# The last pair of heads of an attention kernel: rounding of the attention rows and of the projection weights in smaller pieces, output jobs from tile 7, and the first head's division by the row sums at tile 7 of the next pair

## The chip, the cores and the metric

The kernel runs on all 8 cores of one Trainium2 chip. Each core works on one of 8 images, with no traffic between cores. The metric is the device time of one execution in microseconds, that of the slowest core; lower is better.

## The reference

```python
def _gn(v, G=32, eps=1e-5):            # group norm over (H, W, C/G)
    ...
    return ((g - m) / jnp.sqrt(s + eps)).reshape(v.shape)
# x: (8, 32, 32, 768); 12 heads of 64; N = 1024 positions per image
qkv = jnp.einsum('bnc,cd->bnd', x.reshape(B, N, C), qkv_w) + qkv_b
q = _apply_rope_cat(q, rope)
k = _apply_rope_cat(k, rope)
attn = jnp.einsum('bhqd,bhkd->bhqk', q * SCALE, k)
attn = jax.nn.softmax(attn, axis=-1)
out = jnp.einsum('bhqk,bhkd->bhqd', attn, v)
...
return jnp.einsum('bhwc,cd->bhwd', out, proj_w) + proj_b
# and at the end
x = x + _L0_conv_ref(_gn(x), ...)
```

## The kernel before

Everything is held channel-major: 128 channels by 1024 positions. A float32 product is made of three products of rounded parts: high by high, high by low and low by high, where the high part is the value rounded to the fast float32 format and the low part is what that leaves over. So each operand is rounded once by ScalarE (ACT) and subtracted once by VectorE (DVE) or GpSimd (POOL).

The 12 heads run in 6 pairs (`PAIRS`, p = 0 to 5, the last is `LAST`). A pair has 4 units: head 0 with queries 0 to 511, head 0 with queries 512 to 1023, then head 1 likewise. A unit has 8 tiles of 128 keys, so a pair has 32 tiles, i = 0 to 31. For each tile, TensorE (PE) makes the scores two tiles ahead (`scores`, 2 matmuls into one of three `st` banks), and multiplies the exponentials by the values (`values`, one matmul into `u1` from `p_hi`, one into `u2` from `p_lo`). ACT takes the exponential twice (`exps`, L620 and L621), DVE subtracts to get `p_lo` (`p_low`, L813). POOL adds up the exponentials of a unit (`add_up`, L529, L534), folds them (L542) and makes the low part of the sum (`split_sum`, L547). PE also makes products from which DVE takes row maxima (`maximum`, L834), through two `by` banks.

At the end of a unit DVE writes the undivided rows into `att` (`unit_sum`, L846, L848). The divisors go through DRAM (`sums_to_columns`, `reciprocals`, `spread_reciprocals`), and POOL multiplies (`normalise`, L558, two operations of 64 x 512 for one head). The table `NORMALISE` sets the tile at which POOL does that: head 1 of the pair before at tile 22, head 0 of the pair itself at tile 31.

In pairs 0 to 4, PE fills each tile with the projections of the next pair. The last pair has no next one. There PE fills with the output projection of the first four pairs' channels, 12 output jobs (6 blocks of channels by 2 halves of queries). One job is 12 products, 6 in one tile and 6 in the next, into the single bank `bx`. DVE then empties the bank, adding bias and the residual `x` (`out_part`, L873), into one of six `res` buffers, and only then may PE start the next job. Products 0 to 5 of a job need the weights and the attended rows of pairs 0 and 1, products 6 to 11 those of pairs 2 and 3.

The operands of these jobs are made in the last pair too. The projection weights `wp` come in 6 blocks: ACT makes the high part (L769, 128 x 768) and POOL the low part (L580, into `xn_lo`), by the table `WP_SPLIT`. The rows `att` of pair t are rounded by ACT (`split_att`, L690) and subtracted by DVE (`att_low`, L865; both of its inputs are in SBUF), by the table `ATT_SPLIT`, both halves of queries in one go. `GIVE_WAY` lists tiles at which POOL waits for DVE to have done so many of these subtractions. Each engine runs its instructions in the order in which they are written; a wait holds everything behind it. Within a tile, DVE's order is `unit_sum`, maxima, `p_low`, `att_low`, `out_part`. POOL's is `split_sum`, the wait of `GIVE_WAY`, `add_up` (at odd tiles), weights, `normalise`.

Of the kernel before, what the change touches and what calls it, by code (L numbers as in the profile page):

```python
# [77 lines left out]
NORMALISE = {22: -1, 31: 1}  # L78
# [100 lines left out]
def build(nc, xT, wqkv, bqkv, ropeT, wp, bp, out):  # L179
# [12 lines left out]
    with ExitStack() as ctx:  # L192
# [145 lines left out]
        def _(sp):  # L338
# [75 lines left out]
            for p in range(PAIRS):  # L414
# [6 lines left out]
                if nxt:  # L421
                    if p:
                        load_w("k", e)
                    load_w("v", e)
                else:
                    for t in range(len(wp_raw), CT):
# [3 lines left out]
                    sp.wait_ge(wplo_done, len(wp_raw))  # L430
                    for c in range(2):
                        sp.dma_start(res[c], res_v[c]).then_inc(res_load[c], 16)
                if p:
                    sums_to_columns(p * UNITS - 1)
                if nxt:
                    for half in range(HALVES):
                        rotate(e, "q", half)
                else:
                    for c in range(2, CT):
                        if c == 2:  # L440
                            sp.wait_ge(x_done, X_AT["tr", LAST, 1] + 1)
                        elif c == 3:
                            for h in range(2):
                                sp.wait_ge(set_load[h]["q"], PAIRS * SET["q"])
                                sp.wait_ge(kb_load[h], PAIRS * 16)
                        elif c == 5:
                            sp.wait_ge(wplo_done, CT)
                        sp.dma_start(res[c], res_v[c]).then_inc(res_load[c], 16)
# [147 lines left out]
        def _(act):  # L596
# [137 lines left out]
            for p in range(PAIRS):  # L734
                e, nxt, made, turned_v = p + 1, p < LAST, evacuations(p), transposes(p)
                splits = SPLIT_W if p else FIRST_SPLIT_W
                for i in range(TILES):
# [25 lines left out]
                    if p == LAST:  # L763
# [21 lines left out]
            split_att(LAST, [0])  # L785
# [1 line left out]
            split_att(LAST, [1])

        @block.vector
        def _(dve):  # L790
# [71 lines left out]
            def att_low(t, halves=range(HALVES)):  # L862
                for half in halves:
                    dve.wait_ge(atthi_done, 2 * t + half + 1)
                    v.tensor_tensor(att_lo(t, half), att[:, t, half * Q:half * Q + Q], att_hi(t, half),  # L865
                                    ALU.subtract).then_inc(attlo_done, 1)
# [64 lines left out]
            for p in range(PAIRS):  # L931
                e, nxt, turned_v = p + 1, p < LAST, transposes(p)
                splits = SPLIT_W if p else FIRST_SPLIT_W
                for i in range(TILES):
# [330 lines left out]
```

## Time and profile before

| what | value |
|---|---|
| device time, median of 3 runs (lowest to highest) | 522.62 us (522.29 to 524.79) |
| device time of the profiled execution | 524.28 us |
| span of its slowest core (core 4), first to last instruction | 522.5 us |
| spans of the 8 cores | 517.4 to 522.5 us |
| PE busy in the span | 484.8 us (93%) |
| DVE, ACT, POOL busy | 413.6, 348.8, 361.1 us |

The profiled execution is one execution; 1.8 us of its 524.28 lie outside the span of the slowest core. PE is the engine that is busiest throughout. Its lowest share is near four fifths of the span, where the last pair begins (at about 412 us).

### The profile page before, as it was taken

How to read it: one execution, taken by the hardware profiler on the slowest of the kernel's cores; microseconds unless marked ns; L12 is line 12 of the kernel's file. 1: busy time of each engine (PE TensorE's matmuls, PEld its weight loads, DVE VectorE, ACT ScalarE, POOL GpSimd, SP SyncE). 2: the span in 40 equal slices, each digit the busy share in tenths (PEclk: the TensorE clock that was granted, in tenths of full speed). 3: DMA queues.
4: the chain of work that ended last, by engine and by line, in shares of the span. 5: the costliest groups of instructions: out<-in, count | busy, mean ns of one | idle time of the engine just before them, and what ended most of it. 6: DMA issues, size and time to landing. Idle time of an engine off the chain costs nothing.

```text
span 522.5 us, 7063 instructions; the slowest of 8 cores (517.4 to 522.5 us)
## 1 busy us (share of the span) xinstructions
PE 484.8 (93%) x2104; PEld 374.0 (72%) x2104; DVE 413.6 (79%) x625; ACT 348.8 (67%) x606; POOL 361.1 (69%) x273
## 2 busy tenths in 40 slices
PE   0899999989999999999999999999999886999997
PEld 0678578666887777887778878678777554878785
DVE  4676679988788988779888897997798799674665
ACT  0443368878778687877787687878778885554630
POOL 6000049987759998688998599995989987535610
PEclk9999999999999999999999999999999978999999
DMA  8726620330622335214315226162136445100006
GB/s 199 213 64 162 157 72 31 82 82 21 153 72 71 85 78 114 84 45 122 72 45 129 72 72 135 28 151 62 53 81 184 91 115 197 62 1 1 21 12 241
DMA packets 24229, 48.72 MB, mean 93 GB/s; under 512 B 9344, under 2 KB 9344, under 8 KB 24192
## 3 DMA queue, kind: packets, MB, share of 16 engines
q1 hardware_dynamic: 24192, 48.28, 36.2%
q8 instruction: 17, 0.28, 0.2%
q14 instruction: 20, 0.16, 0.1%
HBM read 19.80 MB, written 3.19 MB: 44 GB/s over the span
## 4 chain that ended last, share of the span: by engine, by line
PE 62%; DVE 12%; ACT 9%; issue 8%; POOL 5%; DMA 3%; SPq 1%; ACTq 0%; DVEq 0%; POOLq 0%
PE bx L1006 14%; PE bx L1024 7%; PE by L1111 6%; PE u L1087 6%; PE st L1068 5%; PE u L1081 5%; PE st L1069 5%; DVE maxes L834 3%; PE st L1006 3%; DMA att<-xT 2%; ACT st L621 2%; DVE p_lo L813 2%; ACT p_hi L620 2%; PE by L1117 2%; PE st L1024 2%
## 5 line engine op out<-in xcount | busy, mean ns | idle before, releaser
L620 ACT ACTIVATE p_hi<-st 128x512 fp32r<-128x512 f32 x192 | 114.8, 598 | 81.0 <-PE st L1069 78.4
L813 DVE TENSOR_TENSOR p_lo<-st,p_hi 128x512 fp32r<-128x512 f32 x192 | 130.6, 682 | 25.1 <-ACT st L621 24.6
L834 DVE TENSOR_REDUCE maxes<-by 128x1 f32<-128x512 f32 x192 | 124.5, 682 | 23.8 <-PE by L1111 23.6
L534 POOL TENSOR_TENSOR acc<-acc,p_hi 128x512 f32<-128x512 f32 x92 | 126.6, 1397 | 20.3 <-ACT p_hi L620 14.3
L621 ACT ACTIVATE st<-st 128x512 f32<-128x512 f32 x192 | 114.4, 596 | 0.0
L529 POOL TENSOR_TENSOR acc<-p_hi 128x512 f32<-128x512 f32 x46 | 64.5, 1424 | 48.8 <-ACT p_hi L620 47.6
L1087 PE MATMUL u<-p_lo,vs 128*128 128x512 f32 x192 | 78.6, 409 | 4.2 <-DVE p_lo L813 2.3
L1081 PE MATMUL u<-p_hi,vs 128*128 128x512 f32 x192 | 77.9, 405 | 2.0 <-issue 1.9
L1068 PE MATMUL st<-qa,ka 128*128 128x512 f32 x192 | 76.4, 398 | 2.6 <-ACT qb L658 2.6
L1069 PE MATMUL st<-qb,kb 128*128 128x512 f32 x192 | 75.8, 395 | 0.0
L1111 PE MATMUL by<-ka,qa 128*128 128x512 f32 x184 | 65.3, 410 | 5.4 <-DVE maxes L834 4.9
L1006 PE MATMUL bx<-xn_hi,w_hi 128*128 128x512 f32 x174 | 68.5, 393 | 0.2 <-DVE w_lo L802 0.2
L1006 PE MATMUL bx<-xn_lo,w_hi 128*128 128x512 f32 x174 | 68.3, 393 | 0.0
L1006 PE MATMUL bx<-xn_hi,w_lo 128*128 128x512 f32 x174 | 68.3, 392 | 0.0
L1087 PEld LDWEIGHTS u<-p_lo,vs 128*128 128x128 f32 x192 | 36.7, 191 | 18.5 <-DVE p_lo L813 6.9
L1111 PEld LDWEIGHTS by<-ka,qa 128*128 128x128 f32 x184 | 35.0, 190 | 20.7 <-DVE maxes L834 13.1
L547 POOL TENSOR_TENSOR sum_lo<-acc_sum,sum_hi 128x512 fp32r<-128x512 f32 x23 | 30.7, 1334 | 23.5 <-ACT sum_hi L686 23.2
L1068 PEld LDWEIGHTS st<-qa,ka 128*128 128x128 f32 x192 | 36.5, 190 | 11.8 <-issue 4.7
L1081 PEld LDWEIGHTS u<-p_hi,vs 128*128 128x128 f32 x192 | 36.6, 191 | 10.5 <-issue 4.3
L1069 PEld LDWEIGHTS st<-qb,kb 128*128 128x128 f32 x192 | 36.5, 190 | 8.2
L1006 PEld LDWEIGHTS bx<-xn_hi,w_hi 128*128 128x128 f32 x174 | 32.7, 188 | 8.5 <-ACT raw_k L634 0.7
L1006 PEld LDWEIGHTS bx<-xn_hi,w_lo 128*128 128x128 f32 x174 | 32.7, 188 | 7.2
(215 smaller groups left out, 804.0 us busy)
## 6 DMA issues: line engine op xcount, KB each, us to landing
w_raw<-wqkv SPq DMA_DIRECT2D x16, 384.0 KB, 3.3
ka<-k_hi SPq DMA_DIRECT2D x24, 256.0 KB, 4.6
att<-xT SPq DMA_DIRECT2D x6, 512.0 KB, 10.2
rot<-raw_q SPq DMA_DIRECT2D x48, 64.0 KB, 2.0
qa<-q_hi SPq DMA_DIRECT2D x12, 256.0 KB, 3.0
qb<-q_hi SPq DMA_DIRECT2D x12, 256.0 KB, 3.7
qa<-raw_q SPq DMA_DIRECT2D x12, 256.0 KB, 4.3
kb<-raw_k SPq DMA_DIRECT2D x12, 256.0 KB, 4.4
```

The lines of the kernel that those rows point to most:

```text
L529: m = g.tensor_tensor(acc[:, j], p_hi[:, j], p_hi[:, 2 + j], ALU.add)
L534: m = g.tensor_tensor(acc[:, j], acc[:, j], p_hi[:, 2 * r + j], ALU.add)
L620: a.activation(p_hi[:, k], st[:, n % ST], ACT.Exp, scale=SCALE).then_inc(hi_done, 1)
L621: a.activation(st[:, n % ST], st[:, n % ST], ACT.Exp, scale=SCALE).then_inc(exp_done, 1)
L813: v.tensor_tensor(p_lo[:, n % (KT // 2)], st[:, n % ST], p_hi[:, i % KT], ALU.subtract).then_inc(lo_done, 1)
L834: v.tensor_reduce(maxes[:, i // 2, i % 2:i % 2 + 1], by[:, bank], AX.X, ALU.max, negate=True).then_inc(y_free[bank], 1)
L1006: return t_.matmul(bank, wt[:, t * P:t * P + P], xt[:, t * N + half * Q:t * N + half * Q + Q], start=i == 0, stop=i == PROD - 1)
L1068: t_.matmul(st[:, n % ST], ka[h][:, key], qa[h][:, qs], start=True, stop=False)
L1069: t_.matmul(st[:, n % ST], kb[h][:, key], qb[h][:, qs], start=False, stop=True).then_inc(st_done, 1)
L1081: t_.matmul(u1[:], vs[h][:, k, 0:2 * D], p_hi[:, k], start=k == 0, stop=k == KT - 1)
L1087: t_.matmul(u2[:], vs[h][:, k, D:3 * D], p_lo[:, n % (KT // 2)], start=k == 0, stop=k == KT - 1).then_inc(pv_done, 1)
L1111: m = t_.matmul(by[:, bank], queries[:, qt * P:qt * P + P], keys[:, kh * Q:kh * Q + Q], start=True, stop=True)
```

## The change

The rounding of the attended rows for pairs 0 to 3 is cut into single halves of queries: all of half 0 in tiles 3 to 7, all of half 1 in tiles 9 to 16 (`ATT_HIGH` for ACT, `ATT_LOW` for DVE, one tile later). The output jobs are reordered, six for half 0 first, and start at tile 7 in place of 6. Each now ends in an even tile. Weights are rounded one block at a time, at tiles 0, 1, 3, 5, 9 and 11. `GIVE_WAY` is rewritten to fit. Head 0's division moves from tile 31 to tile 7 of the next pair; in the last pair it stays behind the last tile. The loads of the residual go to other buffers in another order.

```diff
-NORMALISE = {22: -1, 31: 1}
+NORMALISE = {7: -3, 22: -1}
...
-OUT_JOBS = [(n // HALVES, n % HALVES, 0, OUT_PAIRS) for n in range(CT * HALVES)]
+OUT_JOBS = [(n % CT, n // CT, 0, OUT_PAIRS) for n in range(CT * HALVES)]
-OUT_FIRST, OUT_PRODUCTS = 6, 3 * OUT_PAIRS
+OUT_FIRST, OUT_PRODUCTS = 7, 3 * OUT_PAIRS
...
-GIVE_WAY = {1: 1, 3: 2, 5: 3, 7: 4}
-WP_SPLIT = {0: (0, 1), 2: (2, 3), 8: (4, 5)}
+WP_SPLIT = {0: 0, 1: 1, 3: 2, 5: 3, 9: 4, 11: 5}
 ATT_LATE = TILES // 2 + 10
-ATT_SPLIT = {1: (0,), 3: (1,), 4: (2,), 6: (3,), ATT_LATE: (LAST - 1,)}
+ATT_HIGH = {3: (0, 0), 4: (1, 0), 5: (2, 0), 6: (3, 0), 9: (0, 1), 11: (1, 1), 13: (2, 1), 15: (3, 1)}
+ATT_LOW = {4: (0, 0), 5: (1, 0), 6: (2, 0), 7: (3, 0), 10: (0, 1), 12: (1, 1), 14: (2, 1), 16: (3, 1)}
+GIVE_WAY = {5: 1, 7: 3, 9: 4, 11: 5, 13: 6, 15: 7, 17: 8}
+def att_at(t, half):
+    return half * OUT_PAIRS + t if t < OUT_PAIRS else HALVES * t + half
...
-        res = [sin2[:], cos2[:], raw["v"][:], raw["q"][:], raw["k"][:], rot[:]]
+        res = [raw["v"][:], raw["q"][:], raw["k"][:], sin2[:], cos2[:], rot[:]]
...
-                        pool.wait_ge(attlo_done, 2 * GIVE_WAY[i])
+                        pool.wait_ge(attlo_done, GIVE_WAY[i])
...
+                    if i in NORMALISE and p:
+                        if i == 22:
+                            pool.wait_ge(fold_done, p * UNITS + 3)
+                        normalise(p * UNITS + NORMALISE[i])
                     if nxt:
                         for job in ROPE.get(i, ()):
                             rope(e, *job)
...
+            normalise(LAST_UNIT - 2)
             normalise(LAST_UNIT - 1)
...
-                        pe.wait_ge(attlo_done, 2 * (job[2] + i // 3) + job[1] + 1)
+                        pe.wait_ge(attlo_done, att_at(job[2] + i // 3, job[1]) + 1)
```

POOL, from the end of pair 4 to tile 8 of the last pair. Before (L558 is the division, L580 the low part of one block of weights):

```order
L558 TENSOR_TENSOR att<-att,recip_b 64x512 x2
L580 TENSOR_TENSOR xn_lo<-w_raw,xn_hi 128x768
L580 TENSOR_TENSOR xn_lo<-rot,xn_hi 128x768
L547 TENSOR_TENSOR sum_lo<-acc_sum,sum_hi 128x512
L529 TENSOR_TENSOR acc<-p_hi 128x512 x2
L580 TENSOR_TENSOR xn_lo<-sin,xn_hi 128x768
L580 TENSOR_TENSOR xn_lo<-cos,xn_hi 128x768
L534 TENSOR_TENSOR acc<-acc,p_hi 128x512 x4
L542 TENSOR_TENSOR acc_sum<-acc 128x512
```

The same stretch in the changed kernel, whose lines have moved down by two (L582 is what L580 was, L560 what L558 was):

```order
L582 TENSOR_TENSOR xn_lo<-w_raw,xn_hi 128x768
L549 TENSOR_TENSOR sum_lo<-acc_sum,sum_hi 128x512
L531 TENSOR_TENSOR acc<-p_hi 128x512 x2
L582 TENSOR_TENSOR xn_lo<-rot,xn_hi 128x768
L536 TENSOR_TENSOR acc<-acc,p_hi 128x512 x2
L582 TENSOR_TENSOR xn_lo<-sin,xn_hi 128x768
L536 TENSOR_TENSOR acc<-acc,p_hi 128x512 x2
L544 TENSOR_TENSOR acc_sum<-acc 128x512
L582 TENSOR_TENSOR xn_lo<-cos,xn_hi 128x768
L560 TENSOR_TENSOR att<-att,recip_b 64x512 x2
```

The fourth block of weights (`cos`) stood ahead of the last four additions and the fold; it now stands behind them. The division of 2 x (64 x 512) left the head of the stretch for its end.

DVE in tiles 1 to 8 of the last pair. Before, the subtractions of `att` (L865) stand between the maxima of tiles 1 and 3 and then in pairs:

```order
L813 TENSOR_TENSOR p_lo<-st,p_hi 128x512
L865 TENSOR_TENSOR w_hi<-att,xn_hi 128x512
L865 TENSOR_TENSOR w_lo<-att,xn_hi 128x512
L834 TENSOR_REDUCE maxes<-by 128x1 x2
L813 TENSOR_TENSOR p_lo<-st,p_hi 128x512
L834 TENSOR_REDUCE maxes<-by 128x1 x2
L841 TENSOR_REDUCE neg_m<-maxes 128x4
L813 TENSOR_TENSOR p_lo<-st,p_hi 128x512
L865 TENSOR_TENSOR w_lo<-att,xn_hi 128x512
L865 TENSOR_TENSOR w_lo<-att,xn_lo 128x512
L813 TENSOR_TENSOR p_lo<-st,p_hi 128x512
L865 TENSOR_TENSOR q_hi<-att,xn_lo 128x512 x2
```

In the changed kernel (L870 is the subtraction of `att`, L819 `p_lo`, L840 a maximum):

```order
L840 TENSOR_REDUCE maxes<-by 128x1 x2
L847 TENSOR_REDUCE neg_m<-maxes 128x4
L819 TENSOR_TENSOR p_lo<-st,p_hi 128x512 x2
L870 TENSOR_TENSOR w_hi<-att,xn_hi 128x512
L840 TENSOR_REDUCE maxes<-by 128x1
L819 TENSOR_TENSOR p_lo<-st,p_hi 128x512
L870 TENSOR_TENSOR w_lo<-att,xn_hi 128x512
L819 TENSOR_TENSOR p_lo<-st,p_hi 128x512
L870 TENSOR_TENSOR q_hi<-att,xn_lo 128x512
```

No subtraction of `att` stands ahead of the maxima of tiles 2 and 3 any more, and there is one in a tile where there were two.

DVE in tiles 26 to 28, around the late rounding of pair 4's rows. Before:

```order
L813 TENSOR_TENSOR p_lo<-st,p_hi 128x512
L865 TENSOR_TENSOR ka<-att,qa 128x512 x2
L813 TENSOR_TENSOR p_lo<-st,p_hi 128x512
L873 SCALAR_TENSOR_TENSOR rot<-bx,bias_p,rot 128x512
```

In the changed kernel (L878 empties the output bank):

```order
L819 TENSOR_TENSOR p_lo<-st,p_hi 128x512 x2
L870 TENSOR_TENSOR ka<-att,qa 128x512 x2
L878 SCALAR_TENSOR_TENSOR sin<-bx,bias_p,sin 128x512
```

A job now ends in tile 26 itself, so that the emptying of its bank stands directly behind the two subtractions.

## Rows read from the trace of the kernel before

**Rows 1.** Windows of core 4: PE, PEld, DVE, ACT, POOL busy; PEclk, DMA share, GB/s
```profile
410.00:420.00 10.00, 7.78 (x30) 5.28 (x31) 7.71 (x13) 9.85 (x19) 9.78 (x8) 0.86 0.63 133
420.00:430.00 10.00, 8.24 (x29) 6.08 (x28) 9.97 (x12) 7.74 (x15) 8.62 (x6) 0.80 0.34 104
430.00:440.00 10.00, 6.25 (x24) 3.68 (x22) 10.00 (x12) 7.19 (x14) 7.12 (x5) 1.00 0.79 263
440.00:450.00 10.00, 9.24 (x33) 7.41 (x34) 7.14 (x12) 4.00 (x7) 6.98 (x5) 0.83 0.15 54
```
**Rows 2.** Timeline of PE: start us, us, instruction, [idle before <-releaser]
```profile
412.37 0.39 PE L1068 MATMUL st<-qa,ka 128*128 128x512 f32 x1
...
417.59 1.39 PE L1111 MATMUL by<-ka,qa 128*128 128x512 f32 x2 [1.17 <-DVE maxes L834]
...
423.87 1.39 PE L1111 MATMUL by<-ka,qa 128*128 128x512 f32 x2 [1.76 <-DVE maxes L834]
...
434.66 0.50 PE L1111 MATMUL by<-ka,qa 128*128 128x512 f32 x1 [1.27 <-DVE maxes L834]
...
437.30 0.47 PE L1024 MATMUL bx<-w_hi,xn_hi 128*128 128x512 f32 x1 [0.85 <-DVE k_hi L865]
...
440.76 0.51 PE L1024 MATMUL bx<-xn_hi 128*128 128x512 f32 x1 [1.83 <-DVE sin L873]
...
444.05 0.61 PE L1068 MATMUL st<-qa,ka 128*128 128x512 f32 x1
```
**Rows 3.** The cores: span and mean granted clock
```profile
core 0: 517.4 us, clock 0.997
```
**Rows 4.** Timeline of DVE, two subtractions of `att` and one emptying of a bank
```profile
420.44 2.17 DVE L865 TENSOR_TENSOR w_hi<-att,xn_hi 128x512 fp32r<-128x512 f32 x1
422.53 0.68 DVE L865 TENSOR_TENSOR w_lo<-att,xn_hi 128x512 fp32r<-128x512 f32 x1
...
439.97 0.73 DVE L873 SCALAR_TENSOR_TENSOR sin<-bx,bias_p,sin 128x512 f32<-128x512 f32 x1
```
**Rows 5.** Timeline of POOL at the start of the last pair
```profile
414.72 2.51 POOL L558 TENSOR_TENSOR att<-att,recip_b 64x512 f32<-64x512 f32 x2
417.19 1.82 POOL L580 TENSOR_TENSOR xn_lo<-w_raw,xn_hi 128x768 fp32r<-128x768 f32 x1
418.96 1.84 POOL L580 TENSOR_TENSOR xn_lo<-rot,xn_hi 128x768 fp32r<-128x768 f32 x1
420.76 1.30 POOL L547 TENSOR_TENSOR sum_lo<-acc_sum,sum_hi 128x512 fp32r<-128x512 f32 x1
...
427.55 2.30 POOL L580 TENSOR_TENSOR xn_lo<-cos,xn_hi 128x768 fp32r<-128x768 f32 x1
```
**Rows 6.** Timeline of ACT, high part of the first block of weights
```profile
416.10 0.84 ACT L769 CAST xn_hi<-w_raw 128x768 fp32r<-128x768 f32 x1
```
**Rows 7.** The page, costliest groups: count, busy us, mean ns of one, idle before
```profile
L620 ACT ACTIVATE p_hi<-st 128x512 fp32r<-128x512 f32 x192 | 114.8, 598 | 81.0 <-PE st L1069 78.4
L813 DVE TENSOR_TENSOR p_lo<-st,p_hi 128x512 fp32r<-128x512 f32 x192 | 130.6, 682 | 25.1 <-ACT st L621 24.6
L534 POOL TENSOR_TENSOR acc<-acc,p_hi 128x512 f32<-128x512 f32 x92 | 126.6, 1397 | 20.3 <-ACT p_hi L620 14.3
```
**Rows 8.** The chain of work that ended last: start us, us, six output products
```profile
445.83 1.38 PE bx L1024 x6
```
**Rows 9.** Timeline of POOL, around tile 7 of two middle pairs
```profile
152.79 1.29 POOL L514 TENSOR_TENSOR raw_q<-raw_q,cos 128x512 f32<-128x512 f32 x1 [4.47 <-DMA rot<-raw_q]
...
295.67 1.29 POOL L514 TENSOR_TENSOR raw_q<-raw_q,cos 128x512 f32<-128x512 f32 x1 [6.01 <-DMA rot<-raw_q]
```
**Rows 10.** Timeline of DVE, tile 26 of the last pair
```profile
492.85 2.39 DVE L865 TENSOR_TENSOR ka<-att,qa 128x512 fp32r<-128x512 f32 x2
```
**Rows 11.** Timeline of POOL, tile 26 of the last pair
```profile
493.11 3.30 POOL L558 TENSOR_TENSOR att<-att,recip_b 64x512 f32<-64x512 f32 x2 [1.47 <-DMA recip_b<-reciprocals]
```
**Rows 12.** Timeline of PE, a wait at tile 16 of the last pair
```profile
464.41 0.50 PE L1024 MATMUL bx<-xn_hi 128*128 128x512 f32 x1 [0.38 <-DVE raw_v L873]
```

More of the change, by code:

```diff
@@ L425, in _ @@
                 else:
+                    sp.wait_ge(x_done, X_AT["tr", LAST, 1] + 1)
+                    sp.dma_start(res[0], res_v[0]).then_inc(res_load[0], 16)
                     for t in range(len(wp_raw), CT):
@@ L428, in _ @@
                         sp.dma_start(wp_raw[t % len(wp_raw)], wp_v[t]).then_inc(wp_load[t % len(wp_raw)], 16)
-                    sp.wait_ge(wplo_done, len(wp_raw))
-                    for c in range(2):
+                    for h in range(2):
+                        sp.wait_ge(set_load[h]["q"], PAIRS * SET["q"])
+                        sp.wait_ge(kb_load[h], PAIRS * 16)
+                    for c in range(1, 5):
+                        if c > 2:
+                            sp.wait_ge(wplo_done, c)
                         sp.dma_start(res[c], res_v[c]).then_inc(res_load[c], 16)
@@ L437, in _ @@
                         rotate(e, "q", half)
[L438 to L448, printed above, removed]
                 if p:
                     spread_reciprocals(p * UNITS - 1)
+                if not nxt:
+                    sp.wait_ge(wplo_done, CT)
+                    sp.dma_start(res[5], res_v[5]).then_inc(res_load[5], 16)
                 if nxt and e + 1 < PAIRS:
@@ L577, in _ @@
                     if p == LAST:
-                        for t in WP_SPLIT.get(i, ()):
+                        for t in [WP_SPLIT[i]] if i in WP_SPLIT else []:
                             pool.wait_ge(wphi_done, t + 1)
@@ L686, in split_sum, with split_att @@
                 a.copy(sum_hi[:], acc_sum[:]).then_inc(sumhi_done, 1)
-            def split_att(t, halves=range(HALVES)):
-                for half in halves:
-                    a.copy(att_hi(t, half), att[:, t, half * Q:half * Q + Q]).then_inc(atthi_done, 1)
+            def split_att(t, half):
+                a.copy(att_hi(t, half), att[:, t, half * Q:half * Q + Q]).then_inc(atthi_done, 1)
             def round_x(t):
@@ L766, in _ @@
                             act.wait_ge(x_done, X_AT["v", LAST, 1] + 1)
-                        for t in WP_SPLIT.get(i, ()):
+                        for t in [WP_SPLIT[i]] if i in WP_SPLIT else []:
                             act.wait_ge(wp_load[t % len(wp_raw)], 16 * (t // len(wp_raw)) + 16)
@@ L772, in _ @@
                             act.wait_ge(st_done, LAST * TILES + TILES // 2)
-                        for t in ATT_SPLIT.get(i, ()):
+                            act.wait_ge(att_done, 2 * LAST)
+                            split_att(LAST - 1, 0)
+                            split_att(LAST - 1, 1)
+                        if i in ATT_HIGH:
+                            t, half = ATT_HIGH[i]
                             act.wait_ge(att_done, 2 * t + 2)
-                            split_att(t)
+                            split_att(t, half)
             act.wait_ge(pv_done, PAIRS * TILES)
@@ L784, in _ @@
             act.wait_ge(att_done, 2 * LAST + 2)
[L785 removed]
+            split_att(LAST, 0)
             act.wait_ge(lastatt_done, 2)
[L787 removed]
+            split_att(LAST, 1)
         @block.vector
@@ L860, in reciprocals, with att_low @@
                 v.reciprocal(cols_inv[rows, :], col_sums[rows, :]).then_inc(recip_done, 1)
[L862 to L866, printed above, removed]
+            def att_low(t, half):
+                dve.wait_ge(atthi_done, att_at(t, half) + 1)
+                v.tensor_tensor(att_lo(t, half), att[:, t, half * Q:half * Q + Q], att_hi(t, half),
+                                ALU.subtract).then_inc(attlo_done, 1)
             def out_part(job):
@@ L955, in _ @@
                     if p == LAST:
-                        for t in ATT_SPLIT.get(i, ()):
-                            if t == 2:
+                        if i in ATT_LOW:
+                            if ATT_LOW[i] == (2, 0):
                                 for h in range(2):
@@ L961, in _ @@
                                         dve.wait_ge(set_load[h][o], PAIRS * SET[o])
-                            att_low(t)
+                            att_low(*ATT_LOW[i])
+                        if i == ATT_LATE:
+                            att_low(LAST - 1, 0)
+                            att_low(LAST - 1, 1)
                         for job, _, end in OUT_PLAN[i]:
```

6 lines of the change are left out of this document (1 added, 5 removed).

## The prediction, made before the changed kernel ran

> **What bounds the kernel now.** I read the page first: PE is busy for 93% of the span, so time can only come from its idle stretches or from its clock. Then the windows: the middle pairs hardly idle, and the one hole is the start of the last pair. In four windows from 410 to 450 us PE is busy for 31.5 of 40 us [rows 1]. The granted clock is at 0.86, 0.80 and 0.83 in three of them. Since the clock has two levels, full and half (2.4 and 1.2 GHz), a mean of 0.83 is 34% of the time at half, so 3.4 us in which half the work was done, 1.7 us lost; the three windows lose 1.4 + 2.0 + 1.7 = 5.1 us. Then PE's timeline names the waits: 1.17 and 1.76 us for DVE's maxima, 1.27 for maxima again, 0.85 for a subtraction of `att`, 1.83 for the emptying of `bx` [rows 2]. Each drop of the clock came after one of 1.17, 1.76 or 1.83 us; after those of 1.27 and 0.85 it stayed at full. The stretch runs from the scores of tile 2 at 412.37 to those of tile 11 at 444.05 [rows 2]. Core 0, with fewer drops, spans 517.4 us against 522.5 of core 4 [rows 3]: so the clock is what makes the slowest core.
>
> Behind the waits stands DVE, busy for 9.97 and 10.00 us in two windows [rows 1]. Its subtraction of `att` takes 0.68 us when POOL is idle and 2.17 when POOL works [rows 4]; both inputs are in SBUF, as are POOL's. The 2.17 can be taken apart: POOL's block of weights ended at 418.96 + 1.84 = 420.80, its `sum_lo` at 420.76 + 1.30 = 422.06, and DVE ended at 422.61, 0.55 after that [rows 4, 5]. So DVE waited for what ran, and once more for the next. POOL pays in turn: the block at 427.55 took 2.30 us in place of 1.82 [rows 5], 0.47 more.
>
> **The change, part by part.** The sum is made against the profiled execution, 524.28 us, which is 1.7 above the median of 522.62; the difference is then taken off the median.
>
> *Division at tile 7.* It is 2.5 us of POOL [rows 5]. In pairs 1 to 4 POOL idles at tile 7 until a transfer of the rotated queries lands, four times, for 4.5 to 6.0 us [rows 9]; 2.5 us fit in. Where it stood, the `sum_lo` behind it waits for ACT anyway. Cost and gain 0; without that cover it would push the rotation, and with it the next pair's queries, by up to 2.5 us a pair. In the last pair its going lets POOL begin the weights when ACT has rounded them, at 416.10 + 0.84 = 416.94, not at 417.19 [rows 5, 6].
>
> *Maxima of tiles 1 to 3.* The subtractions that stood ahead of them (2.17 + 0.68) are gone, so the wait of 1.76 before 423.87 and its drop go. The 1.17 before 417.59 stays: it comes from ACT and DVE at tile 0, before the change bites. PE would reach tile 4 some 2.5 us earlier.
>
> *What is late next.* Products 9 to 11 of the first job (tile 8) need block 3 of the weights, which POOL now makes behind all additions and the fold of the unit. POOL's chain from 416.94: four blocks at 1.8, `sum_lo` 1.25, six additions at 1.25 (two last 2.51 [rows 5]; the mean in [rows 7] holds waits for DVE), fold 1.3: 7.2 + 1.25 + 7.5 + 1.3 = 17.25, to 434.2. Four subtractions of half 0 fall into it, at 0.47 each, 1.9: 436.1, and with a semaphore's way 436.4. PE's own work from 412.37 to there is 56 products at 0.23 (six take 1.38 [rows 8]) and some 1.5 us of transposes and small ones, 14.4 us, to 426.8; with the waits that stay it is there at about 432. So PE waits about 4 us at tile 8, and all that was won before it is hidden in this wait: POOL sets the stretch. From 436.4 three products at half clock (0.43 each) and two of `values` bring the scores of tile 11 to 438.5, where they were at 444.05: **-5.5**. The rest of that drop costs 0.5 more than before there: **+0.5**. Six products fewer are done by then, since jobs start a tile later: **+1.4**.
>
> *Half 1 in tiles 10 to 16.* Each subtraction now stands just ahead of the emptying of `bx` in the same tile. From the start of tile 10: scores 0.46, two exponentials to about 1.75 (0.6 each, the second begun 0.5 after the first [rows 7]), `p_lo` to 2.4, subtraction to 3.05 if POOL is idle, to 4.2 if it must be waited for; then 0.73 [rows 4] and a semaphore, so 3.9 or 5.0. The job ends at 2.5 and PE has six products (1.4) before it wants the bank, at 3.9. Free of POOL it costs nothing, else 1.1. At tile 10 POOL is in a block of weights: **+1.1**. From tile 11 POOL waits for DVE first (the new `GIVE_WAY`), so tiles 12 and 14 go free. Behind that wait in POOL's queue stand additions which ACT needs only 6 tiles later. Tiles 16 and 24, where `unit_sum` comes on top: **+0.5** and **+0.3**. The two waits of 0.38 there before, at 464.41 [rows 12] and a like one, go: **-0.8**.
>
> *Tile 26.* The two subtractions of pair 4's rows took 2.39 us from 492.85, because POOL's division began at 493.11 [rows 10, 11]. Before, no bank was waiting. Now one is: emptied at 492.85 + 2.39 + 0.73 = 495.95, wanted at about 494.15, so 1.8 us. If DVE gets in ahead of the division it is 0.75. I take **+1.4**, nearer to the row.
>
> *The last job* ends at tile 30, three products (0.7) before the tail wants `bx`, which is free after about 1.0: **+0.3**.
>
> Sum: -5.5 + 0.5 + 1.4 + 1.1 + 0.5 + 0.3 + 1.4 + 0.3 - 0.8 = **-0.8 us**: 523.5 for a profiled execution, **521.8** for the median, within 0.5% (2.6 us, about what a measurement here can tell from no change).
>
> Of the lock between DVE and POOL the Trainium skill (SBUF — State Buffer, section SBUF: two separate sides) says that whichever starts first holds the shared ports for the whole instruction and the other fully blocks. The 2.17 us are two POOL instructions long, so the row says that a waiting DVE can lose a second time. By the page tile 10 costs at most 1.1; by the row up to 1.3 more. The sum keeps 1.1, and the range holds the other.
>
> **The rivals.** *Faster, 518.6.* POOL's weights are ready at 434.2, because DVE's subtractions fall into gaps (-1.9), and tiles 10 and 26 miss POOL (-0.6 and -0.7): -0.8 - 3.2 = -4.0. For it: a free subtraction costs 0.68, and POOL has idle time. Against: POOL's chain has no gap up to tile 8.
>
> *Slower, 525.6.* The banks' waits at tiles 10 and 26 each bring a drop of the clock. It is one mechanism: a job ends in the tile where DVE subtracts `att`, PE idles for over 1.1 us, and 1.7 to 2.0 us are lost per drop [rows 1]. For it: 1.17 us sufficed once. Against: 1.27 did not. Twice 1.8 gives -0.8 + 3.6 = +2.8; it decides from the second drop on.
>
> *The change does nothing to the hole* (DVE is the bound with the same work in it): the wait at tile 8 lasts to about 440 because the subtractions of pair 3's half come last, 0. In the price it lies within the forecast's range. Against: only four of eight are asked for by then.
>
> **How the numbers follow.** Forecast near -0.8 (519.9 to 524.5): 0.45. Faster: 0.33. Slower: 0.17. Nothing: 0.05. The range takes in both rivals but for their tails: 518.3 to 525.6. Faster by over 0.5% (under 520.0) 0.33, within 0.47, slower 0.20; the slower case gets a little from a part of it that I can't see, such as a transfer of the residual behind a wait.
>
> **What would show it.** In the changed kernel: no wait of PE for maxima between 421 and 430; a wait of some 4 us before the tenth product of the first job, released by POOL's block `cos`, near 436.4, and half clock after it; POOL idle at tile 7 of the middle pairs shorter by 2.5, nothing behind it moved; a wait for the emptied bank of about 1 us at tile 11 and 1 to 2 us at tile 27. It would be wrong if POOL's block comes at 434 or before, if another core's drops of the clock decide, or if a subtraction waits twice as a rule.

## The result, and the profile after

| | before | after |
|---|---|---|
| median of 20 runs | 522.90 us | 522.24 us |
| profiled execution | 524.28 us | 521.56 us |
| span of the slowest core in it | 522.5 us (core 4) | 519.8 us (core 2) |
| spans of the 8 cores | 517.4 to 522.5 us | 516.6 to 519.8 us |

The ratio is 0.9984 with a 95% interval of 0.9977 to 0.9992, which puts the change at -0.8 us, within the 0.5% that count as no change. A large stretch has been rearranged for that, so the question is where the gain at the start of the last pair went.

The windows of core 2, the slowest, in the columns of [rows 1]:

```profile
410.00:420.00 10.00, 8.00 (x30) 5.47 (x30) 8.29 (x14) 7.91 (x15) 7.66 (x6) 0.83 0.77 161
420.00:430.00 10.00, 8.87 (x39) 6.29 (x37) 7.67 (x12) 9.54 (x17) 9.92 (x8) 1.00 0.77 283
430.00:440.00 10.00, 7.00 (x17) 5.28 (x18) 8.81 (x12) 5.56 (x11) 7.17 (x5) 0.66 0.16 55
440.00:450.00 10.00, 9.00 (x41) 7.10 (x40) 7.06 (x12) 5.26 (x10) 8.91 (x7) 1.00 0.01 2
```

DVE is no longer full in any of them. One window is now worse than any of [rows 1]: 430 to 440, with PE busy for 7.00 us and the granted clock at 0.66, which is two thirds of the window at half clock. PE's timeline says what stands there:

```profile
410.09 0.39 PE L1076 MATMUL st<-qa,ka 128*128 128x512 f32 x1
...
415.30 1.18 PE L1119 MATMUL by<-ka,qa 128*128 128x512 f32 x2 [1.16 <-DVE maxes L840]
...
422.18 0.63 PE L1125 MATMUL by<-ident_r,neg_m 128*128 128x128 f32 x4 [0.51 <-DVE neg_m L847]
...
430.48 0.47 PE L1032 MATMUL bx<-xn_lo,xn_hi 128*128 128x512 f32 x1 [1.06 <-DVE q_hi L870]
...
433.94 0.77 PE L1032 MATMUL bx<-w_hi,xn_hi 128*128 128x512 f32 x1 [2.52 <-DVE k_hi L870]
...
436.21 0.63 PE L1076 MATMUL st<-qa,ka 128*128 128x512 f32 x1
...
445.85 0.50 PE L1032 MATMUL bx<-xn_hi 128*128 128x512 f32 x1 [1.00 <-DVE raw_q L878]
...
489.78 0.50 PE L1032 MATMUL bx<-xn_hi 128*128 128x512 f32 x1 [1.20 <-DVE sin L878]
...
499.54 0.47 PE L1032 MATMUL bx<-qa,xn_hi 128*128 128x512 f32 x1 [0.25 <-DVE rot L878]
```

Against [rows 2] the waits of 1.76 and 1.27 for maxima and the 1.83 for the first bank are gone. In their place stand 1.06 + 2.52 us at tile 8, before products 6 and 9 of the first job, and new waits for emptied banks at tiles 11 and 27. The last pair begins 2.28 us earlier here (410.09 against 412.37). That is not the change's doing, as far as the traces tell. Its first scores begin at other times on every core of one execution: from 406.29 to 408.88 on the eight cores here, from 406.40 to 410.30 in the trace of before, where core 4 comes last of all:

```profile
406.70 0.47 PE L1068 MATMUL st<-qa,ka 128*128 128x512 f32 x1 [0.43 <-ACT qb L658]
410.30 0.47 PE L1068 MATMUL st<-qa,ka 128*128 128x512 f32 x1 [0.35 <-ACT qb L658]
```

These are cores 0 and 4 of before. From these first scores to the end of the span, the mean of the eight cores was 111.5 us before and is 111.0 now, which is a gain of about 0.5 and agrees with the medians.

Offsets are therefore taken from the scores of tile 2. Those of tile 11 come 436.21 - 410.09 = 26.12 after them, where they came after 31.68: 5.56 us won. From there to the end of the span it is 519.8 - 436.21 = 83.59 us where it was 522.5 - 444.05 = 78.45: 5.14 given back.

Who released the wait at tile 8? DVE's and POOL's timelines of core 2, in order of time:

```profile
428.90 1.43 DVE L870 TENSOR_TENSOR q_hi<-att,xn_lo 128x512 fp32r<-128x512 f32 x1
...
431.45 2.33 DVE L870 TENSOR_TENSOR k_hi<-att,w_hi 128x512 fp32r<-128x512 f32 x1
...
443.15 1.98 DVE L870 TENSOR_TENSOR w_lo<-att,xn_hi 128x512 fp32r<-128x512 f32 x1
...
486.68 2.38 DVE L870 TENSOR_TENSOR ka<-att,qa 128x512 fp32r<-128x512 f32 x2
```

```profile
429.86 1.62 POOL L544 TENSOR_TENSOR acc_sum<-acc 128x512 f32<-128x512 f32 x1
431.43 1.81 POOL L582 TENSOR_TENSOR xn_lo<-cos,xn_hi 128x768 fp32r<-128x768 f32 x1
433.19 2.96 POOL L560 TENSOR_TENSOR att<-att,recip_b 64x512 f32<-64x512 f32 x2
...
486.94 3.25 POOL L560 TENSOR_TENSOR att<-att,recip_b 64x512 f32<-64x512 f32 x2 [1.51 <-DMA recip_b<-reciprocals]
```

DVE's fourth subtraction began at 431.45. The fold ended at 429.86 + 1.62 = 431.48, POOL's block `cos` at 431.43 + 1.81 = 433.24, and DVE at 433.78, 0.54 behind the block. So it lost twice, as in [rows 4, 5]: to what ran and to what stood behind that in POOL's queue. Both operands of PE's product came out of the same encounter, the block first. On 6 of the 8 cores DVE's subtraction was the later (PE's wait is 2.51 to 2.53 us), on cores 3 and 6 POOL's block (3.68 and 3.67). The wait is longer there because PE arrives sooner. Its end is nearly the same everywhere: 18.55 to 18.83 us after PE's first wait of 1.15 or 1.16. Cores 3 and 6 have no drop of the clock at the wait of 1.15 in tile 2 and reach tile 8 sooner; DVE is then through before the block begins.

### The profile page after: what moved, and what is told of

Same layout as the page of the kernel before. It is cut to its first block, busy times and chain, and to the rows that moved or that the text cites. A ratio compares the mean times of both kernels' runs of the same rounds, so it can differ in the third digit from the quotient of the medians.

```text
span 519.8 us, 7063 instructions; the slowest of 8 cores (516.6 to 519.8 us)
## 1 busy us (share of the span) xinstructions
PE 483.9 (93%) x2104; PEld 374.7 (72%) x2104; DVE 412.6 (79%) x625; ACT 348.8 (67%) x606; POOL 360.9 (69%) x273
## 4 chain that ended last, share of the span: by engine, by line
PE 62%; DVE 14%; ACT 10%; issue 9%; DMA 3%; SPq 1%; POOL 1%; ACTq 0%; DVEq 0%; POOLq 0%
PE bx L1014 14%; PE bx L1032 7%; PE by L1119 6%; PE u L1095 6%; PE st L1076 5%; PE st L1077 5%; PE u L1089 5%; DVE maxes L840 4%; PE st L1014 3%; DVE p_lo L819 3%; ACT st L624 3%; DMA att<-xT 2%; PE by L1125 2%; DVE raw_k L825 2%; ACT p_hi L623 2%
## 5 line engine op out<-in xcount | busy, mean ns | idle before, releaser
L819 DVE TENSOR_TENSOR p_lo<-st,p_hi 128x512 fp32r<-128x512 f32 x192 | 130.6, 683 | 26.6 <-ACT st L624 25.8
L840 DVE TENSOR_REDUCE maxes<-by 128x1 f32<-128x512 f32 x192 | 124.6, 682 | 22.1 <-PE by L1119 21.9
L531 POOL TENSOR_TENSOR acc<-p_hi 128x512 f32<-128x512 f32 x46 | 63.0, 1390 | 47.6 <-ACT p_hi L623 47.6
L560 POOL TENSOR_TENSOR att<-att,recip_b 64x512 f32<-64x512 f32 x23 | 30.4, 1339 | 13.2 <-DMA recip_b<-reciprocals 12.8
```

The costliest lines, as they stand in the source:

```text
L531: m = g.tensor_tensor(acc[:, j], p_hi[:, j], p_hi[:, 2 + j], ALU.add)
L819: v.tensor_tensor(p_lo[:, n % (KT // 2)], st[:, n % ST], p_hi[:, i % KT], ALU.subtract).then_inc(lo_done, 1)
L840: v.tensor_reduce(maxes[:, i // 2, i % 2:i % 2 + 1], by[:, bank], AX.X, ALU.max, negate=True).then_inc(y_free[bank], 1)
```

## The experiments

All were timed in five rounds; ratios are against the kernel before in the same rounds, with 95% intervals. Kernels 1 to 4, 5 to 8, 9 and 10, and 11 and 12 ran together. "Kernel 3" is the kernel of experiment 3, and so on; a core number always comes with "core".

### 1 and 2: the division alone, and the division back

```diff
 # before, with only the table NORMALISE and the place of its loop changed
-NORMALISE = {22: -1, 31: 1}
+NORMALISE = {7: -3, 22: -1}
```

> The kernel before with one part of the change: head 0's division at tile 7 of the next pair. Theory (idle cover): the middle pairs' idle time of POOL at tile 7, 4.5 to 6.0 us, is shorter by 2.5 and nothing behind it moves; in the last pair the first block of weights starts 0.25 us earlier; the time stays within 0.3 us of before. Rival (POOL's work at tile 31 was in the way, or is now ahead of the rotation): a gain or loss of 1 us or more.

Measured: 523.05 us, ratio 1.0002 (0.9992 to 1.0012). The cover of [rows 9] holds. It is seen in the changed kernel's POOL too, at tile 7 of a middle pair, where the first rotation waits 1.97 us for its transfer, behind the division:

```profile
146.92 2.54 POOL L560 TENSOR_TENSOR att<-att,recip_b 64x512 f32<-64x512 f32 x2
151.43 1.29 POOL L516 TENSOR_TENSOR raw_q<-raw_q,cos 128x512 f32<-128x512 f32 x1 [1.97 <-DMA rot<-raw_q]
```

1.97 + 2.54 = 4.5, the idle time that the first of [rows 9] shows without it. Kernel 1's own trace has 1.96 to 1.98 us there (cores 0, 2 and 4).

```diff
 # after, with the division back at tile 31
-NORMALISE = {7: -3, 22: -1}
+NORMALISE = {22: -1, 31: 1}
```

> The changed kernel with head 0's division back at tile 31 of its own pair. Theory: same as the changed kernel within 0.3 us, since the division at tile 7 of the last pair stands behind the block of weights that PE waits for, and the first block starts only 0.25 us later. Rival (the division keeps DVE from its subtractions in tiles 7 and 8, or delays the sums of the next unit): 0.5 to 2 us below the changed kernel.

Measured: 521.64 us, 0.9972 (0.9958 to 0.9985), against 0.9984 for the changed kernel; the intervals overlap, so no loss from moving it is shown. The wait at tile 8 is still 2.51 us on the slowest core, and it ends some 0.3 us later after PE's first wait (18.9 to 19.0) on seven of the eight cores. The division's place is worth nothing that these runs can tell.

### 3, 4 and 5: the block of weights one tile earlier, the late rounding one tile later

```diff
-WP_SPLIT = {0: 0, 1: 1, 3: 2, 5: 3, 9: 4, 11: 5}
+WP_SPLIT = {0: 0, 1: 1, 3: 2, 4: 3, 9: 4, 11: 5}
```

> The changed kernel with the fourth block of weights rounded at tile 4, ahead of two additions and the fold. Theory A (POOL's chain of weights sets the wait at tile 8, and DVE's fourth subtraction only comes out close to it): POOL's block is ready some 4 us earlier, the wait of 2.5 us before the tenth product falls to 0.5 to 1.5, and the time falls by 1 to 2 us. Theory B (DVE's subtraction, which waited for two POOL instructions in a row, 2.33 us, is the one that sets it): it waits for an addition and the fold instead, the wait stays at 2 us or more and the time stays within 0.5 us of the changed kernel.

```diff
-ATT_LATE = TILES // 2 + 10
+ATT_LATE = TILES // 2 + 11
```

> The changed kernel with the late rounding and subtraction of pair 4's rows at tile 27, where no job ends. Theory: the wait of 1.20 us before the first product at tile 27 goes and none of this size comes in its place; the time falls by 1.0 to 1.2 us against the changed kernel. Rival (work is only moved, and the next job's emptying or the tail waits instead): within 0.3 us of it.

> The changed kernel with both mends: the fourth block of weights at tile 4 and the late rounding of pair 4 at tile 27. If the two waits are separate, their gains add: each took 1.2 to 1.3 us off the changed kernel's ratio, so about 2.5 us together, some 3.3 us under the kernel before (ratio 0.9937). Rival (both only reach a common bound, the work of PE or DVE): no better than either alone, ratio near 0.996.

Measured: 520.73 us, 0.9955 (0.9942 to 0.9968) for the block; 520.65 us, 0.9963 (0.9949 to 0.9976) for the late rounding; 519.74 us, 0.9935 (0.9923 to 0.9947) for both. The second takes out just the wait at tile 27, which was 1.15 to 1.20 us on five cores of the changed kernel and absent on cores 0, 1 and 5. Its ratio lies 0.0021, or 1.1 us, under the changed kernel's. The gains add: 0.0029 + 0.0021 under 0.9984 would be 0.9934.

Kernel 4 doesn't differ from the changed kernel up to tile 8, and in its trace it is POOL's block that PE waits for on six of eight cores, DVE's subtraction on two. On core 4:

```profile
434.49 0.50 PE L1032 MATMUL bx<-w_hi,xn_hi 128*128 128x512 f32 x1 [3.67 <-POOL xn_lo L582]
```

So which of the two comes last changes with the execution; the moment doesn't (18.53 to 18.84 us after the first wait).

In kernel 3 the release at tile 8 comes 1.1 us earlier after the first wait (17.5 us, where it was 18.6), less than the 1.8 us of the block that moved. On six cores the wait is 0.86 or 0.87 us. On the slowest, core 4, it is

```profile
434.13 0.47 PE L1032 MATMUL bx<-w_hi,xn_hi 128*128 128x512 f32 x1 [1.99 <-DVE k_hi L870]
```

with POOL's block done 3.6 us before. There and on core 3 the fourth subtraction took 1.78 and 1.79 us beside POOL's additions. On the other six it ran undisturbed (0.68 us) and PE waited for it all the same, since DVE comes to it late: its second and third took 1.07 to 2.08 and 1.18 us. With the block out of the way the wait shrinks and all eight cores name DVE. The time, 1.5 us under the changed kernel's, is that of theory A; the wait is that of A on six cores and of B on two.

### 6: POOL waits for DVE's subtractions before it goes on

To kernel 5 (block and late rounding moved) this is added: at tile 5 POOL waits until DVE has done all four subtractions of half 0.

```diff
-GIVE_WAY = {5: 1, 7: 3, 9: 4, 11: 5, 13: 6, 15: 7, 17: 8}
+GIVE_WAY = {5: 4, 7: 4, 9: 4, 11: 5, 13: 6, 15: 7, 17: 8}
```

> As e5_both, and POOL waits at tile 5 for all four subtractions of half 0 before its last two additions. Theory (what is left of the wait at tile 8 is DVE waiting for POOL: 1.20, 1.73 and 1.78 us for subtractions that take 0.68 free): these three take 0.7, the wait before the tenth product falls from 0.9 to 2.0 us to under 0.5, and the time falls by 0.5 to 1.5 us against e5_both. Rival (ACT's or PE's own order sets when the fourth subtraction can begin, or POOL's later additions hold the next unit): within 0.3 us of e5_both or slower.

Measured: 522.97 us, 0.9992 (0.998 to 1.0004), 3 us slower than kernel 5. At tile 8 it did a part of what it should: the fourth subtraction takes 0.68 us on every core, and the wait is 0.66 to 1.18 us, where kernel 5 has 0.86 or 0.87 on four cores and 1.97 to 1.99 on the other four. Under 0.5 had been expected, but the second subtraction still took up to 2.23 us. And tile 10 got far worse. PE's, DVE's and POOL's timelines of core 0, the slowest:

```profile
433.16 0.47 PE L1032 MATMUL bx<-w_hi,xn_hi 128*128 128x512 f32 x1 [0.66 <-DVE k_hi L870]
446.27 0.55 PE L1032 MATMUL bx<-xn_hi 128*128 128x512 f32 x1 [4.43 <-DVE raw_q L878]
...
440.52 5.03 DVE L870 TENSOR_TENSOR w_lo<-att,xn_hi 128x512 fp32r<-128x512 f32 x1
...
439.46 1.31 POOL L549 TENSOR_TENSOR sum_lo<-acc_sum,sum_hi 128x512 fp32r<-128x512 f32 x1
440.70 2.55 POOL L531 TENSOR_TENSOR acc<-p_hi 128x512 f32<-128x512 f32 x2
443.16 1.84 POOL L582 TENSOR_TENSOR xn_lo<-w_raw,xn_hi 128x768 fp32r<-128x768 f32 x1
445.63 2.50 POOL L536 TENSOR_TENSOR acc<-acc,p_hi 128x512 f32<-128x512 f32 x2 [0.63 <-DVE w_lo L870]
```

An operation that takes 0.68 us when POOL is idle took 5.03. It lost to the end of `sum_lo`, to two additions and to a block of weights, and ended at 445.55, 0.55 behind the block's end at 445.00. It got in only when POOL stood still, and POOL stood still only because its next instruction waits for this very subtraction (the last row). On 7 of 8 cores it took 5.00 to 5.03 us. On core 2 it took 3.30: there it got in after the two additions, ahead of the block, without POOL standing still. What decides between the two is not shown. The waiting POOL had shifted its work until it ran without a gap from the division, which ended at 439.5, to 445.00.

### 7 and 8: jobs from tile 6 again

```diff
-OUT_FIRST, OUT_PRODUCTS = 7, 3 * OUT_PAIRS
+OUT_FIRST, OUT_PRODUCTS = 6, 3 * OUT_PAIRS
```

> The changed kernel with the output jobs from tile 6, as they were before, so that jobs end in odd tiles. Theory by my sum: the six products that were put off come back (-1.4), the waits for an emptied bank after tiles 10 and 26 go (-1.0 and -1.2), two waits of 0.38 come back at tiles 16 and 24 (+0.8), the wait at tile 7 or 8 ends at the same moment as in the changed kernel since POOL's fourth block and DVE's fourth subtraction set it: 2 to 3 us below the changed kernel. Rival (the first products at tile 6 now wait for the second subtraction, and a longer idle stretch brings half clock for longer): within 1 us of the changed kernel.

Measured: 521.11 us, 0.9968 (0.9956 to 0.9979), 0.8 us under the changed kernel (the intervals just overlap) and not the 2 to 3 expected. The waits for emptied banks at tiles 11 and 27 did go. The release of the wait for `k_hi` did not move. On core 4, one of the two slowest at 520.0 us, it came 433.88 - 415.28 = 18.6 us after the first one, as in the changed kernel (433.94 - 415.30 = 18.6), and the wait is as long:

```profile
415.28 1.39 PE L1119 MATMUL by<-ka,qa 128*128 128x512 f32 x2 [1.16 <-DVE maxes L840]
...
433.88 0.77 PE L1032 MATMUL bx<-w_hi,xn_hi 128*128 128x512 f32 x1 [2.52 <-DVE k_hi L870]
```

It now stands at tile 7. The six early products are done in time that was idle anyway, but the scores and values of one tile come behind the wait instead of ahead of it. The rival, within 1 us of the changed kernel, is what came: the products at tile 6 now wait 0.7 to 1.6 us for the second subtraction.

> Jobs from tile 6, the fourth block of weights at tile 4, and POOL waiting at tile 5 for all four subtractions of half 0; the late rounding of pair 4 stays at tile 26, where no job ends now. If the parts add: 3 to 4 us below the changed kernel, the fastest of all. Rival (PE now reaches the second half of the first job earlier than ACT and DVE can have the fourth subtraction ready): the same as e6_pool_waits within 0.5 us.

Kernel 8 adds the block at tile 4 and the wait of kernel 6 to it. Measured: 522.85 us, 0.9991 (0.9979 to 1.0004), where 3 to 4 us under the changed kernel had been expected if the parts added. The subtraction at tile 10 takes 3.52 to 3.57 us. PE waits up to 2.7 us at tile 6 for the second subtraction, and 1.51 to 1.57 us at tile 12 for `neg_m`, which stands in DVE's queue behind the subtraction that POOL keeps out.

### 9 and 10: POOL also lets the subtraction of tile 10 go first

```diff
 # kernel 9: kernel 6, and POOL at tile 9 waits for the fifth subtraction, not the fourth
-GIVE_WAY = {5: 4, 7: 4, 9: 4, 11: 5, 13: 6, 15: 7, 17: 8}
+GIVE_WAY = {5: 4, 7: 4, 9: 5, 11: 5, 13: 6, 15: 7, 17: 8}
 # kernel 10: kernel 5 with the same number
-GIVE_WAY = {5: 1, 7: 3, 9: 4, 11: 5, 13: 6, 15: 7, 17: 8}
+GIVE_WAY = {5: 1, 7: 3, 9: 5, 11: 5, 13: 6, 15: 7, 17: 8}
```

> e6_pool_waits with one number changed: POOL waits at tile 9 for the fifth subtraction (half 1 of pair 0, DVE's tile 10) before its additions, so that it stands idle while DVE subtracts. In e6_pool_waits that subtraction took 5.03 us beside three POOL instructions in a row, and PE waited 4.43 us for the bank behind it. Theory (a waiting subtraction of DVE loses to each POOL instruction that is queued without a gap): it takes 0.7 us, the 4.43 us of PE go to under 0.5, half clock after it goes too, and the time falls by 4 us or more against e6_pool_waits, to a ratio of about 0.992. Rival (something else at tile 10 holds DVE or PE, a load or ACT): the subtraction or the wait stays above 2 us and the time within 1 us of e6_pool_waits.

> e5_both with the same one number changed. There the subtraction at tile 10 took 1.3 us on six cores and 0.7 on two, so at most 0.6 us is to be had: 0 to 0.6 us below e5_both, ratio 0.9925 to 0.9935. Rival (POOL idle at tile 9 makes it late for what follows, the sums of the next unit): 0.5 us or more above e5_both.

Measured: 517.26 us, 0.9879 (0.9858 to 0.9901) for kernel 9; 518.64 us, 0.9909 (0.989 to 0.9928) for kernel 10. One number takes 0.0113 off kernel 6, about 5.9 us. Kernel 6 had lost 3 us by its own wait, though: against kernel 5, which has neither wait, kernel 9 is 0.0056 or 2.9 us better, and kernel 10 0.0026 or 1.4 us, where at most 0.6 had been expected. The intervals of kernels 9 and 10 overlap, so a gain from the wait at tile 5 isn't shown. Kernel 9 on core 4, its slowest (516.0 us), in the rows that answer to those of kernel 6:

```profile
433.66 0.47 PE L1032 MATMUL bx<-w_hi,xn_hi 128*128 128x512 f32 x1 [0.69 <-DVE k_hi L870]
442.51 0.50 PE L1032 MATMUL bx<-xn_hi 128*128 128x512 f32 x1 [0.17 <-DVE raw_q L878]
...
441.03 0.77 DVE L870 TENSOR_TENSOR w_lo<-att,xn_hi 128x512 fp32r<-128x512 f32 x1
...
441.87 2.54 POOL L531 TENSOR_TENSOR acc<-p_hi 128x512 f32<-128x512 f32 x2 [0.63 <-DVE w_lo L870]
```

POOL idles for 0.63 us, and for that the subtraction takes 0.77 us and PE waits 0.17 in place of 4.43. The windows of the same core show what the quiet stretch is worth:

```profile
430.00:440.00 10.00, 8.59 (x34) 6.22 (x35) 9.13 (x15) 7.41 (x14) 6.33 (x6) 1.00 0.28 100
440.00:450.00 10.00, 9.64 (x44) 7.29 (x43) 8.35 (x14) 6.70 (x12) 9.37 (x7) 1.00 0.11 28
```

The granted clock is full in both, where the changed kernel had 0.66 in the first. Not all of that is kernel 9's doing: in kernel 3 that window is already at 1.00 on six of the eight cores. Kernel 9 beats both kernels of the study.

### 11: let every subtraction go first

```diff
 # kernel 9 with
-GIVE_WAY = {5: 4, 7: 4, 9: 5, 11: 5, 13: 6, 15: 7, 17: 8}
+GIVE_WAY = {5: 4, 9: 5, 11: 6, 13: 7, 15: 8}
```

> e9_waits_yield9 with POOL also waiting one place earlier at tiles 11, 13 and 15, for the sixth, seventh and eighth subtraction. In e9_waits_yield9 those at tiles 12 and 14 took 1.61 and 1.41 us beside POOL, and one wait of PE for the bank of 0.41 us is left. Theory: all of half 1 take 0.7 us, no wait of PE over 0.3 us is left between tiles 9 and 16, and the time is 0 to 0.5 us below e9_waits_yield9, which the interval may not tell. Rival (POOL falls behind and ACT waits for its additions): 0.5 us or more above.

Measured: 517.18 us, 0.9884 (0.9864 to 0.9905). The subtractions at tiles 12 and 14, still 1.60 to 1.62 and 1.38 to 1.41 us in kernel 9, are down to 0.68 each, on core 2:

```profile
439.77 0.78 DVE L870 TENSOR_TENSOR w_lo<-att,xn_hi 128x512 fp32r<-128x512 f32 x1
...
445.16 0.68 DVE L870 TENSOR_TENSOR w_lo<-att,xn_lo 128x512 fp32r<-128x512 f32 x1
...
450.91 0.68 DVE L870 TENSOR_TENSOR q_hi<-att,xn_lo 128x512 fp32r<-128x512 f32 x1
```

PE's waits of about 0.2 and 0.4 us at tiles 13 and 15 are gone with them. The intervals of kernels 9 and 11 are all but the same, so the times don't show what this is worth. In the one trace of each, the mean of the eight cores from the first scores of the last pair to the end is 107.2 us in kernel 9 and 105.9 in kernel 11, which speaks for a gain.

### 12: the one number in the changed kernel

```diff
 # after, with
-GIVE_WAY = {5: 1, 7: 3, 9: 4, 11: 5, 13: 6, 15: 7, 17: 8}
+GIVE_WAY = {5: 1, 7: 3, 9: 5, 11: 5, 13: 6, 15: 7, 17: 8}
```

> The changed kernel with POOL waiting at tile 9 for the fifth subtraction, and nothing else. In the changed kernel that subtraction took 0.7 to 2.2 us, by core, and three cores of eight, the slowest two among them, waited 1.00 to 1.24 us for the bank behind it. Theory: the subtraction takes 0.7 us on every core, these waits go, and the time falls by 0.5 to 1.1 us against the changed kernel, to a ratio of 0.9965 to 0.9975. Rival (the slowest core is set by the wait at tile 8 and its half clock, whatever comes at tile 10): within 0.3 us of the changed kernel.

Measured: 522.13 us, 0.9981 (0.9968 to 0.9993): nothing that can be told from the changed kernel's 0.9984, where 0.5 to 1.1 us had been expected. Core 7 shows where it went, since in the changed kernel and here its last pair begins alike (407.28 and 407.39) and PE is released alike at tile 8 (at 433.19 by DVE and at 433.24 by POOL's block). The scores of tiles 14, 16 and 18 in the changed kernel, with the wait at tile 11:

```profile
445.09 0.50 PE L1032 MATMUL bx<-xn_hi 128*128 128x512 f32 x1 [1.04 <-DVE raw_q L878]
...
446.59 0.39 PE L1076 MATMUL st<-qa,ka 128*128 128x512 f32 x1
...
452.30 0.39 PE L1076 MATMUL st<-qa,ka 128*128 128x512 f32 x1
...
457.60 0.39 PE L1076 MATMUL st<-qa,ka 128*128 128x512 f32 x1
```

And in kernel 12:

```profile
445.39 0.39 PE L1076 MATMUL st<-qa,ka 128*128 128x512 f32 x1
...
450.09 0.50 PE L1032 MATMUL bx<-xn_hi 128*128 128x512 f32 x1 [0.18 <-DVE raw_k L878]
...
451.59 0.39 PE L1076 MATMUL st<-qa,ka 128*128 128x512 f32 x1
...
456.08 0.50 PE L1032 MATMUL bx<-xn_hi 128*128 128x512 f32 x1 [0.42 <-DVE sin L878]
...
457.58 0.40 PE L1076 MATMUL st<-qa,ka 128*128 128x512 f32 x1
```

1.20 us ahead at tile 14, 0.71 at tile 16, 0.02 at tile 18. POOL, held back once, then runs without a gap, and the subtractions of tiles 12 and 14 meet it (1.66 and 1.40 us on core 2). The stretch pays the same debt in two instalments. Kernel 9 pays them too (1.61 and 1.41 us), but gains what stands ahead, at tile 8 and in the clock. That this is the whole difference between the two is argued from the rows, not tested.

## Why the prediction came out near, and which of its steps did not

The forecast was 521.8 us and the median 522.24; the change of -0.8 was forecast and -0.8 measured. The sum of nine terms hit that closer than its terms did, and one premise doesn't hold. The terms, on core 2 against core 4 of before:

- *Scores of tile 11, -5.5.* Measured -5.56. The wait at tile 8 came as forecast in place and in its end: PE starts again 433.94 - 410.09 = 23.85 us after the scores of tile 2, where 436.4 - 412.37 = 24.0 stood in the working. Of the 4 us of waiting, 1.06 + 2.52 = 3.58 came.
- *Who sets it: right about POOL, wrong about what PE waits for, and lucky in the time.* The prediction named POOL's block `cos`. It was the last operand on 2 of 8 cores, and on 6 of 8 in kernel 4; on the others it was DVE's fourth subtraction, held up by that block. The block ended at 433.24, which is 435.5 counted as in [rows 2], 0.6 us sooner than the 436.1 of the working, and DVE's 0.54 us behind it made up for that. The conclusion that POOL's chain of weights sets the stretch is half the matter. Kernel 3 moves a block of 1.8 us out of the way and 1.1 are gained, with 0.86 to 1.99 us of wait left to DVE. Holding POOL back as well (kernels 6 and 9) takes that to 0.66 to 1.18.
- *Rest of the half clock, +0.5: sized too small.* It lasts from the release at 433.94 to about 440.05, when the duration of a product falls from 0.60 to 0.42. From the scores of tile 11 to those of tile 12 it takes 440.77 - 436.21 = 4.56 us, where before took 3.00 (444.05 to 447.05): +1.6. On the other cores it is +0.2 to +1.5.
- *Tile 10, +1.1.* The wait is 1.00 on core 2, and 1.24 and 1.04 on cores 0 and 7. These are the three slowest cores (519.8, 519.5 and 519.6 us); the other five wait 0.56 or less there and span 516.6 to 517.8. Cores 0 and 2 also begin their last pair latest (408.88 and 408.02), so the wait is a part of the difference only.
- *Tiles 12 and 14, free: missed on five cores.* The prediction had POOL wait for DVE first from tile 11 on. But `GIVE_WAY` asks at tile 11 for the fifth subtraction, that of tile 10, so the sixth has POOL's whole queue beside it. It took 0.68 us on cores 0, 2 and 7, and 1.95 to 1.97 on the other five, where PE then waited 0.53 to 0.57 us at tile 13.
- *Tiles 16 and 24, +0.5 and +0.3: not there.* From tile 12 on core 2 has no wait for a bank until tile 27.
- *The two old waits, -0.8.* Gone, as forecast.
- *Tile 26, +1.4.* 1.20 measured, and nothing on three of the eight cores. The two subtractions took 2.38 us beside the division of 3.25, the twin of [rows 10, 11]. Kernel 4 takes the wait out, and the time falls by 1.1.
- *Last job, +0.3.* 0.25 measured.
- *Six products fewer, +1.4: the framing failed.* As a count of work left behind tile 11 it holds. As a price of starting at tile 7 it doesn't: kernel 7 starts at tile 6 and gets 0.8, for the wait then hides a tile less of scores and values.

With these sizes the later part gives 1.6 + 1.4 + 1.0 + 1.2 + 0.25 - 0.8 = +4.65, where 5.14 was measured; the other 0.5 stays open. Two misses, +1.1 for the clock and -0.8 for tiles 16 and 24, nearly cancelled: that the sum came out so near is in part luck.

*The premise that the clock makes the slowest core* doesn't hold. Of the 5.1 us between cores 0 and 4 of before, 3.60 were there before the last pair began (406.70 and 410.30, above), and up to 410 us the granted clock is 1.00 on both. Core 2 of that execution spans 517.4 us too, with a clock of 0.69 from 420 to 430. The clock costs time, but which core is slowest was decided more by its start.

*The rival "faster"* wanted a block ready at 434.2, because subtractions fall into gaps. It came at 435.5 on that scale, and there were hardly any gaps: POOL was busy for 9.92 of 10 us from 420 to 430. *The rival "slower"* (its +2.8 make 525.4, not the 525.6 written) asked for a drop of the clock after the banks' waits. On core 2 the windows behind both of them, 440 to 450 above and 490 to 500, show 1.00. *That the hole stays* was refuted by the -5.56.

On the lock between DVE and POOL, kernel 6 decides what the 2.17 us had hinted at: after a wait for the running instruction of 0.25 us, DVE lost to three more in a row. The Trainium skill (SBUF — State Buffer, section SBUF: two separate sides) has the later engine blocked until the one that started first has finished its instruction. That covers the first 0.25 us here, and the trace's 5.03 us go beyond it. Had DVE lost to the running instruction alone, it would have ended 0.55 us behind `sum_lo`, at 441.3, and PE's wait would have been about 0.2 us; it was 4.43.

## What to carry to other kernels

When two engines contend and one has a queue without gaps, take the length of that queue, and not one instruction, as the bound of what the waiting one can lose (it got in earlier on core 2 of kernel 6); then look whether its result stands ahead of something that the bound engine needs. What helped here is a short wait placed in the other engine's queue at the point where the needed operation comes up. After placing one, look at the next such points, since work that is held back came again as a gapless run one or two tiles later: kernel 6 lost 3 us by that, and kernel 12 gained nothing. Where a wait has two operands behind it that end within half a microsecond, take each away in turn before naming the one that sets it, and look at all cores. Before explaining why one core is the slowest, look at when its stretch began.

## What the runs showed of the hardware

- A subtraction on DVE with both inputs in SBUF, 0.68 us alone, took 1.43, 1.98, 2.33 and up to 5.03 us beside POOL, in the last case over four POOL instructions. In these cases it ended 0.54 or 0.55 us behind the POOL instruction that it had last lost to. Against it, POOL lost 0.3 to 0.5 us when DVE got in between (a fold of 1.62 where others take 1.29, a pair of additions of 2.99 where others take 2.54).
- Waits of similar length did and did not bring PE down to half clock. On the cores of the changed kernel the same wait of 1.15 us at tile 2 was followed by 1.39 us for two products (1.40 on core 1; half clock) on cores 0, 1, 4 and 5, and by 1.10 and 1.09 on 3 and 6, whose granted clock from 410 to 420 is 1.00 (2 and 7 lie between); waits of 1.00 and 1.20 us on core 2 were followed by full clock. The wait at tile 8 was followed by half clock on all eight cores, but not by its length: for 6.1 us after the 2.52 of core 2, and for 3.7 after the 3.68 of core 3. The kernel before had long stretches too: a clock of 0.69 and 0.66 from 420 to 430 on its cores 2 and 7, which is over 6 of 10 us at half.
- The cores of one execution differ in when their last pair begins, by 2.6 us here and by 3.9 in the trace of before, though they share no work. A comparison of two traces in absolute time would have put 2.28 us of that down to the change.
